# Graph layer kernel: first matrix of the edge network as 64-row halves over VectorE transposes, one-hots that read a PSUM bank, finished nodes in the first matrix's two banks

## The diff under test

Five things are done at once, all in the second layer.

1. The turned scalars are made by DVE (`scalars`, a transpose of 32 by 32 blocks straight to SBUF, two batches ahead) in place of a PE transpose and an ACT copy. The PSUM bank `ps_t` goes.
2. `hidden_layer` then makes four products of 64 rows, two in the upper and two in the lower half of PE's rows, into two banks. The first matrix lies in two tiles of weights instead of four. `silu` becomes two instructions of 256 columns, one a bank, which also put the columns in order; `place_of` changes where a gathered tile lands in its quad.
3. `iota` is copied once to a new PSUM bank, `ps_a` (`numbers`), and the harmonics of each batch are copied there (`harmonics`), before the one-hots read them. Each of the two one-hot instructions now has one input in SBUF and one in PSUM.
4. `features` and `products` lose their bank. They write into the free halves of the two banks of `hidden_layer`. So PE waits for the silu to have read a bank before it writes there for the node tile, and in `hidden_layer`, at `h` = 1, 2 and 3, for ACT to have copied what was written for the node tile.
5. ACT copies the result of `products` to SBUF (`result`, tile `made`), and `finish` on DVE reads it from there.

```diff
-            wfc1 = sb("wfc1", [P, PAIRS, P])
+            wfc1 = sb("wfc1", [P, 2, P])
...
-            scal_t = sb("scal_t", [P, P])
+            scal_t = sb("scal_t", [P, 2, P])
...
-            ps_t = ps("ps_t", [P, 512])
-            ps_h = ps("ps_h", [P, PAIRS, P])
+            ps_h = ps("ps_h", [P, 2, 512])
...
-            ps_f = ps("ps_f", [P, 512])
+            ps_a = ps("ps_a", [P, 512])
...
+            numbers, harmonics = ps_a[:, 0:32], ps_a[:, 32:32 + 4 * BATCH]
+
+            def place_of(v):
+                return v % 2 * 2 + v // 2
...
-                        nc.vector.tensor_tensor(oh, iota[:, 0:32].unsqueeze(1).broadcast_to([P, BATCH, 32]),
+                        nc.vector.tensor_tensor(oh, numbers.unsqueeze(1).broadcast_to([P, BATCH, 32]),
...
+                        reached(dve, s_oh, k)
+                        nc.vector.tensor_copy(harmonics, a4[:, h, :, :].rearrange("p g w -> p (g w)")).then_inc(s_harm, 1)
+                        dve.wait_ge(s_harm, k + 1)
                         nc.vector.tensor_tensor(onehot_sh[:, h, :, :, :], oh.unsqueeze(2).broadcast_to([P, BATCH, 4, 32]),
-                                                a4[:, h, :, :].rearrange("p g (v c) -> p (g v) c", c=4).unsqueeze(3).broadcast_to([P, BATCH, 4, 32]),
+                                                harmonics.rearrange("p (v c) -> p v c", c=4).unsqueeze(3).broadcast_to([P, BATCH, 4, 32]),
                                                 ALU.mult).then_inc(s_oh, 1)
+
+                    def scalars(t, h):
+                        k = t * AHEAD + h
+                        reached(dve, s_h, k - 1)
+                        dve.wait_ge(s_a16[h], (t + 1) * 16)
+                        nc.vector.transpose(scal_t[:, h % 2, :], a16[:, h, :, :].rearrange("p g w -> p (g w)")).then_inc(s_scal_t, 1)
...
-                        nc.vector.scalar_tensor_tensor(y[:, :], ps_f[:, 0:D0], gate[:, 3:4], base[:, :], ALU.mult, ALU.add).then_inc(s_y, 1)
+                        nc.vector.scalar_tensor_tensor(y[:, :], made[:, 0:D0], gate[:, 3:4], base[:, :], ALU.mult, ALU.add).then_inc(s_y, 1)
...
-                        nc.scalar.activation(hidden[:, par, :, :], ps_h[:, :, :], ACT.Silu, scale=0.25).then_inc(s_hid, 1)
+                        for b in range(2):
+                            last = nc.scalar.activation(hidden[:, par, :, b * 64:b * 64 + 64].rearrange("p b (a e) -> p b a e", a=2),
+                                                        ps_h[:, b, 0:2 * P].rearrange("p (a b e) -> p b a e", a=2, b=PAIRS), ACT.Silu, scale=0.25)
+                        last.then_inc(s_hid, 1)
...
+                    def result(i):
+                        reached(act, s_y, i)
+                        act.wait_ge(s_fo, i + 1)
+                        nc.scalar.copy(made[:, :], ps_h[:, 0, 256:256 + OUT]).then_inc(s_fr, 1)
...
-                        for j in range(PAIRS):
-                            last = nc.tensor.matmul(ps_h[:, j, :], wfc1[:, j, :], scal_t[:, :], start=(j == 0), stop=(j == PAIRS - 1))
+                        for a in (0, 2, 1, 3):
+                            rows = slice(a // 2 * 64, a // 2 * 64 + 64)
+                            last = nc.tensor.matmul(ps_h[:, a // 2, a % 2 * P:a % 2 * P + P], wfc1[rows, a % 2, :], scal_t[rows, par, :],
+                                                    start=True, stop=True, tile_position=(a // 2 * 64, 0))
...
-                    def features(i, half):
+                    def features(i, half, k):
+                        reached(pe, s_hid, k)
...
-                            reached(pe, s_y, i)
+                            reached(pe, s_fr, i)
...
-                                hidden_layer(k + 1)
-                            if not last or h < AHEAD - 2:
-                                transposed(t + (h + 2) // AHEAD, (h + 2) % AHEAD)
+                                if tile is not None:
+                                    if h in (1, 2):
+                                        pe.wait_ge(s_fc, tile * 4 + 2 * h)
+                                    if h == 3:
+                                        pe.wait_ge(s_fr, tile + 1)
+                                hidden_layer(k + 1, (h + 1) % 2)
```

More of the change, by code:

```diff
@@ L2186, in gnn_kernel @@
             base = sb("base", [P, D0])
+            made = sb("made", [P, OUT])
             gate = sb("gate", [P, 4])
@@ L2203, in gnn_kernel @@
             s_index, s_hot, s_oh = sem("index"), sem("hot"), sem("oh")
-            s_t, s_scal_t, s_h, s_hid, s_wt = (sem(n) for n in ("t", "scal_t", "h", "hid", "wt"))
+            s_scal_t, s_h, s_hid, s_wt = (sem(n) for n in ("scal_t", "h", "hid", "wt"))
             s_msg, s_m, s_add = sem("msg"), sem("m"), sem("add")
-            s_full, s_clear, s_ft, s_fc, s_fo = (sem(n) for n in ("full", "clear", "ft", "fc", "fo"))
+            s_full, s_clear, s_ft, s_fc, s_fo, s_fr = (sem(n) for n in ("full", "clear", "ft", "fc", "fo", "fr"))
             s_gate, s_y, s_bn, s_var, s_std, s_rstd, s_x2 = (sem(n) for n in ("gate", "y", "bn", "var", "std", "rstd", "x2"))
@@ L2222, in load_scalars @@
                         k = t * AHEAD + h
-                        reached(sp, s_t, k - AHEAD + 1)
+                        reached(sp, s_scal_t, k - AHEAD + 1)
                         sp.dma_start(a16[:, h, :, :], of16[:, bass.ds(k * 2, 2), :]).then_inc(s_a16[h], 16)
@@ L2359, in finish @@
                     def finish(i):
[L2360 to L2361 removed]
+                        dve.wait_ge(s_fr, i + 1)
+                        nc.vector.tensor_scalar(gate[:, 0:1], made[:, D0 + 1:D0 + 2], 1.0, None, ALU.max).then_inc(s_gate, 1)
                         dve.wait_ge(s_gate, i * 4 + 1)
@@ L2386, in iteration @@
                             k = t * AHEAD + h
+                            if not (last and h >= AHEAD - 2):
+                                scalars(t + (h + 2) // AHEAD, (h + 2) % AHEAD)
                             message(t, h, 0)
@@ L2399, in iteration @@
                                 finish(tile)
+                    nc.vector.tensor_copy(numbers, iota[:, 0:32]).then_inc(s_numbers, 1)
+                    scalars(0, 0)
+                    scalars(0, 1)
+                    dve.wait_ge(s_numbers, 1)
                     onehots(0, 0)
@@ L2419, in _ @@
                 def _(act):
[L2420 to L2423, removed]
                     def silu(k, par):
@@ L2462, in iteration @@
                                     features(tile, h - 1)
+                                if h == 3:
+                                    result(tile)
                             if not last or h < AHEAD - 1:
                                 silu(k + 1, (h + 1) % 2)
-                            if not last or h < AHEAD - 2:
-                                transposed(k + 2)
                             if not last:
@@ L2488, in _ @@
                             features(i, half)
+                        result(i)
                         deviation(i)
@@ L2565, in iteration @@
                             if tile is not None:
+                                hidden = k + (1 if last and h == AHEAD - 1 else 2)
                                 if h < 2:
-                                    features(tile, h)
+                                    features(tile, h, hidden)
                                 if h == 2:
-                                    products(tile)
+                                    products(tile, hidden)
                     pe.wait_ge(s_w, WEIGHTS)
@@ L2574, in _ @@
                     pe.wait_ge(s_clean, 1)
-                    transposed(0, 0)
-                    hidden_layer(0)
-                    transposed(0, 1)
+                    hidden_layer(0, 0)
                     iteration(0)
@@ L2587, in _ @@
                         for half in range(2):
-                            features(i, half)
-                        products(i)
+                            features(i, half, BATCHES)
+                        products(i, BATCHES)
         sums_tab = scratch["sums"]
```

37 lines of the change are left out of this document (16 added, 21 removed).

## What the kernel has to compute

```python
# per edge: 16 scalars -> 64 hidden -> 192 weights
h = jax.nn.silu(edge_scalars @ (Wfc1 / sqrt(16)))
w = h @ (Wfc2 / sqrt(64))
w0, w1, w2, w3 = w[:, :64], w[:, 64:128], w[:, 128:160], w[:, 160:192]
e0, e1 = f0[edge_src], f1[edge_src]              # gathered source features
sh0, sh1 = edge_attr_sh[:, :1], edge_attr_sh[:, 1:4]
mid0 = w0 * e0 * sh0
mid1 = w3 * einsum('eum,em->eu', e1, sh1) / sqrt(3)
mid2 = w1[:, :, None] * e0[:, :, None] * sh1[:, None, :]
mid3 = w2[:, :, None] * e1 * sh0[:, :, None]
# mean over the edges of each destination node, then per node
scal, vec = concat(mean(mid0), mean(mid1)), concat(mean(mid2), mean(mid3))
alpha = scal @ Wa * a * inv96
conv = concat(scal @ Wl2_s, einsum('num,uv->nvm', vec, Wl2_v)) * a * inv96
out = layernorm(x + sc + alpha * conv)
```

## The kernel as it stood

| | before |
|---|---|
| median of three runs | 5180.01 us (5175.09 to 5181.54) |
| profiled execution, its own time | 5182.05 us |
| its span | 5180.4 us |
| second layer, first gather to last | 3048.4 to 5131.5 us |
| busy in the whole span | PE 3943.4, DVE 3934.3, POOL 3168.3, ACT 1179.5 us |

### One profiled run, no edit

The page is one execution under the profiler, slowest core; times in us unless marked ns, Lnnn a source line. Parts: engine busy times, 40 slices in busy tenths (PEclk is TensorE's granted clock), DMA queues, the critical chain, the costliest instruction groups (busy, mean ns, idle before and its releaser), DMA issues. The chain is left out here.

```text
span 5180.4 us, 115619 instructions
## 1 busy us (share of the span) xinstructions
PE 3943.4 (76%) x33893; PEld 3103.6 (60%) x33893; DVE 3934.3 (76%) x6917; ACT 1179.5 (23%) x3364; POOL 3168.3 (61%) x3249
## 2 busy tenths in 40 slices
PE   4677777777777778859998877777777777777776
PEld 3455555555555556649987665555555555555554
DVE  8799999999999999747776466666666666666665
ACT  1233333333333333310001221111111111111111
POOL 0577777777777777750000147777777777777774
PEclk8798888888888889879998888888888888888887
DMA  3444444444444444448885233333333333333332
GB/s 118 126 118 114 114 114 115 113 114 114 114 113 115 114 113 127 117 131 275 271 271 184 80 89 72 73 73 73 73 74 74 74 73 72 73 73 73 73 73 49
DMA packets 602395, 572.30 MB, mean 110 GB/s; under 512 B 183060, under 2 KB 491412, under 8 KB 602308
## 3 DMA queue, kind: packets, MB, share of 16 engines
q0 software_dynamic: 150528, 258.71, 18.4%
q1 hardware_dynamic: 414772, 227.28, 17.3%
q10 hardware_dynamic: 37008, 85.28, 5.3%
HBM read 412.44 MB, written 158.52 MB: 110 GB/s over the span
## 5 line engine op out<-in xcount | busy, mean ns | idle before, releaser
L2293 POOL DMA_INDIRECT q_fg<-f,q_index x1568 | 1605.6, 1024 | 493.1 <-issue 476.8
L1026 POOL DMA_INDIRECT messages<-stage,place x1568 | 1507.5, 961 | 617.5 <-issue 443.6
L1328 PEld LDWEIGHTS ps_m<-by_attr,turned 128*128 128x128 f32 x6272 | 1023.0, 213 | 220.2 <-issue 137.6
L1328 PE MATMUL ps_m<-by_attr,turned 128*128 128x160 f32 x6272 | 1124.5, 337 | 10.4 <-DVE by_attr L1118 6.5
L2512 PE MATMUL q_ps_w<-q_wfc,q_hidden 64*128 64x192 f32 x3136 | 420.1, 390 | 385.8 <-DVE q_prod L2336 384.3
L2525 PE MATMUL q_ps_m<-q_prod,q_onehot_sh 128*32 128x160 f32 x12544 | 622.3, 350 | 68.9 <-DVE q_sums L2350 68.2
L1237 ACT COPY stage<-ps_m 128x320 f32<-128x320 f32 x784 | 344.9, 441 | 1319.5 <-PE ps_m L1328 1316.8
L2334 DVE TENSOR_TENSOR q_prod<-q_ps_w,q_fg 128x256 f32<-128x256 f32 x784 | 295.8, 419 | 445.9 <-DMA q_fg<-f,q_index 382.8
L2525 PEld LDWEIGHTS q_ps_m<-q_prod,q_onehot_sh 128*32 128x32 f32 x12544 | 419.2, 126 | 244.1 <-DVE q_sums L2350 160.8
L2512 PEld LDWEIGHTS q_ps_w<-q_wfc,q_hidden 64*128 64x128 f32 x3136 | 288.3, 212 | 456.2 <-DVE q_prod L2336 409.3
L1118 DVE STREAM_TRANSPOSE by_attr<-by_node 128x2048 f32<-128x2048 f32 (+1 forms) x294 | 547.9, 1915 | 2.7 <-ACT by_node L1212 2.7
(11 more groups left out here) (245 smaller groups left out, 4334.8 us busy)
## 6 DMA issues: line engine op xcount, KB each, us to landing
nat<-in_edge_attr SPq DMA_DIRECT2D x392, 256.0 KB
rows_in<-messages ACTq DMA_DIRECT2D x208, 324.0 KB, 3.4
rows_in<-messages SPq DMA_DIRECT2D x208, 324.0 KB, 3.4
messages<-stage,place POOLq DMA_INDIRECT x1568
q_fg<-f,q_index POOLq DMA_INDIRECT x1568
messages<-zeros ACTq DMA_DIRECT2D x49, 324.0 KB, 2.2
q_a<-in_edge_attr SPq DMA_DIRECT2D x196, 64.0 KB
xw<-in_x SPq DMA_DIRECT2D x98, 80.0 KB
```

What stands on the lines that cost most here:

```text
L1026: nc.gpsimd.indirect_dma_start(out=msgs, out_offset=bass.IndirectOffsetOnAxis(ap=place[:, r, k:k + 1], axis=0), in_=stage[:, r, k, :], in_ ...
L1328: last = nc.tensor.matmul(ps_m[g % BANKS][:, k % 2 * D0:k % 2 * D0 + D0], turned[:, r, half, k * P:(k + 1) * P], by_attr[:, r, k, :, half] ...
L2293: nc.gpsimd.indirect_dma_start(out=fg[:, i, v, :], out_offset=None, in_=f_tab, in_offset=bass.IndirectOffsetOnAxis(ap=index[:, i // 2, i % ...
```

## Measured

Faster: a run takes 2.2% less time than it did.

The changed kernel has a median of 5064.18 us (5061.96 to 5068.00, eight runs), the kernel before, run beside it, 5179.53 us (5171.38 to 5188.92, eight runs). The ratio is 0.9778, with a 95% interval from 0.9767 to 0.9789: 109 to 121 us faster. The forecast was 5071 us.

A forecast was written before the change was run, and what follows sets the result against it. POOL's own gather pace was taken to bound the second layer. From 5182.05 us, 122.3 of holds came off, 12 of residue and 1 at the end were added: 5072.8, forecast as 5071 us for the median; range 5054 to 5115.

The forecast's parts named there:

- The residue of 12 us: Gathers still held by the node tile's DVE instructions: 9 us for the `clear`, 3 for the result and normalisation.
- a coin toss: Whether the next gather begins just within the `clear` of each node tile: 18 us if so, 9 taken.
- Part 2: DVE's added transpose and copy to PSUM: 0.50 us a batch, hidden, cost 0, bounds 0 and +49 us.
- The cover: DVE's slack per iteration, its need of 36.8 us against the gathers' new pace of 40.0: 3.2 us.
- Part 3: First matrix on PE as halves, 0.61 us instead of 1.16; PE saves some 0.8 us a batch, gain 0.
- Part 4: PE's new waits for ACT's copies in `hidden_layer`: cost 0, other bound 221 us.
- Part 5: After the last gather, two node tiles each get a copy of 162 columns: +1 us, bounds 0 and +2.
- The sum: Profiled execution's 5182.05 us - 122.3 + 12 + 1 = 5072.8 us, forecast as 5071 us for the median.
- A: Rival, 12%: the `clear`, result and normalisation each catch a gather in every node tile, 41 us; time 5100 us.
- B: Rival, 8%: DVE becomes the second layer's bound, at about 41 us an iteration; time about 5120 us.
- C: Rival, 6%: something else about the one-hots holds the gathers, so POOL stays as it is; time 5181 us.
- D: Rival, 4%: PE's granted clock falls to a mean of 0.55 in the second layer; slower, 5243 us.

The follow-up runs named there:

- three_gathers: The changed kernel with the fourth gather of each quad left out, so part of the output is missing: 4849.01 us, ratio 0.9360 to the kernel before.
- after_again: The changed kernel measured once more, with nothing altered: 5065.73 us, ratio 0.9778 to the kernel before.
- sbuf_large: The changed kernel with only the large one-hot reading two SBUF tensors again, without the copy of the harmonics: 5169.16 us, ratio 0.9991 to the kernel before.
- sbuf_small: The changed kernel with only the small one-hot reading two SBUF tensors again: 5068.05 us, ratio 0.9795 to the kernel before.
- dve_one_more: The changed kernel with one more DVE copy of 384 numbers from PSUM a batch: 5062.41 us, ratio 0.9774 to the kernel before.
- clear_psum: The changed kernel with the zero that the `clear` copies taken from PSUM: 5057.50 us, ratio 0.9766 to the kernel before.
- dve_three_more: The changed kernel with three more DVE copies of 384 numbers from PSUM a batch: 5260.23 us, ratio 1.0138 to the kernel before.
- no_holds: Only the DVE transposes and PSUM-reading one-hots of the change, plus the `clear`'s zero and the result `y` in PSUM: 5056.12 us, ratio 0.9746 to the kernel before.

## Looking back

### Why the prediction was right, point by point

- **The bound is POOL's own pace.** Shown: a quarter of the gathers less takes 217 us off (`three_gathers` against `after_again`), 102 us more of DVE's work costs nothing.
- **A gather begun while DVE reads two SBUF tensors is held to that instruction's end, plus 0.81 us.** Shown by `sbuf_large` and `sbuf_small`. All 122.0 us of the one-hots' holds went.
- **The residue of 12 us.** Its size was about right and its split nearly so: the `clear` took 8.1 us where the sum had 9, the result 2.5 (3.5 in `after_again`) of the 3 for both others. That the `clear`'s share came so close is in part luck: it was half of a coin toss, and the holds fell out at 27 to 32 gathers and 6.9 to 8.3 us in three profiles of the changed kernel, at 17 and 4.4 us in `dve_one_more`. The step that failed is the normalisation: I had it as one more instruction that holds a gather. It can be one (10 gathers in `clear_psum`), but it held none in after. Behind a `clear` that has held a gather it was held itself, 0.2 us in 31 tiles. The prediction treated the hold as one-way.
- **Part 2, DVE.** 304 + 195 ns and 34 ns of wait are 0.53 us a batch, against 0.50: the copy hit exactly, the transpose of 128 columns was mis-sized by 35 ns, as a line drawn through sizes of 1024 and 2048 columns says little about the fixed part. Hidden, as forecast. The cover was sized at 3.2 us an iteration, from a need of 36.8. The runs bracket it: `three_gathers` gives a need of 35.3 and so 4.7 us of cover, `dve_three_more` 43.65 - 12 x 0.533 = 37.3 and so 2.7 us. The wait for gathers is 182 us, not about 150.
- **Part 3, PE.** The first matrix was to take 0.61 us. In the timeline of PE it takes 0.71 to 0.72:

```profile
3997.16 0.71 PE L2520 MATMUL q_ps_h<-q_scal_t,q_wfc 64*128 64x128 f32 x8 [0.38 <-ACT q_tb L2466]
...
3998.13 0.92 PE L2530 MATMUL q_ps_w<-q_wfc,q_hidden 64*128 64x192 f32 x8 [0.25 <-DVE q_prod L2350]
...
4006.95 0.72 PE L2520 MATMUL q_ps_h<-q_scal_t,q_wfc 64*128 64x128 f32 x8 [0.25 <-ACT q_made L2472]
```

  Scaling the 0.92 us by columns left out what doesn't shrink with them. PE saves 114.5 / 196 = 0.58 us a batch, not 0.8. Worth nothing, as forecast.
- **Part 4, PE's new waits.** 18.7 and 16.4 us in all, and hidden: the second matrix at 3998.13 still waits last for the message, and the kernel without the waits takes the same time.
- **Part 5, the end.** 50.3 us against 48.9: 1.4 us, where I had 1.
- **The sum.** On the profiled executions it said 109.3 us; they differ by 106.9, and would by 111.6 without the 3 ns by which this execution's POOL DMAs were longer everywhere. The medians differ by 115.3 us, 7 us more than the forecast had. Little of these 7 us comes from the layer: the sum has 2083.1 - 122.3 + 12 = 1972.8 us from the first gather to the end of the last, and the three profiles of the changed kernel have 1976.1, 1972.4 and 1970.3. Ahead of the layer the first gather was at 3048.5 us in the one profile of before, and lies between 3038.7 and 3046.9 in all thirteen others, though the code ahead of the layer's block is the same. Whether the change shortens it or that profile was a long one isn't shown.
- **The rivals.** A fell: the three instructions of a node tile hold some 10 us, not 41, since the gathers do not fall in step with them (see 4001.05, where one begins 0.04 us into the `clear` and takes 0.95). B fell with DVE's 182 us of slack; `dve_three_more` shows what it would have looked like. C fell with the one-hots. D fell: the granted clock is 0.85 in the stretch, it was 0.86.

### What to carry to other kernels

Where GpSimd issues DMAs back to back and sets the pace, look at the distribution of their durations and not at the mean alone: a few that take up to twice the median, each ending a fixed time after the same VectorE instruction, are a hold. One input of that instruction moved to PSUM removes it, even where a copy of 195 ns must be added or the instruction becomes slower, as long as VectorE has slack. Afterwards ask which other VectorE instructions with two SBUF inputs, or SBUF-to-SBUF copies, now meet the DMAs, and leave savings on engines that wait anyway to the end.

### What the runs showed of the hardware

- The exclusion works in both directions. A gather begun 0.06 us into the 0.49 us `clear` took 1.24 us; a normalisation begun 0.31 us after such a gather's release took 0.58 us, not 0.36.
- The edge of a hold is sharp. In before the 17 gathers begun up to 43 ns into line 2322 weren't held (0.94 to 0.95 us), and all 165 begun between 48 ns and 1.05 us into it ended 0.81 to 0.83 us after it. Where the gather wasn't held DVE was, a little: at 4001.05 it took 0.95 us, and the `clear`, begun at 4001.01, took 0.56 us.
- With the copy there is a second place in the gather. In `dve_one_more` seven `clear` instructions began 0.38 to 0.51 us after a gather's start and lengthened that gather, to between 0.99 and 1.11 us; the seven begun 0.54 to 0.70 us after it were lengthened themselves, to between 0.56 and 0.72 us; those begun 0.04 to 0.25 us, or 0.84 us and more, after it did neither. The `tensor_tensor` has no such place: in `sbuf_large` 14 large one-hots began 0.48 to 0.55 us after a gather had, and all these gathers took 0.94 to 0.95 us. Which access of the gather lies in either place isn't shown.
- All POOL DMAs of one execution can be 3 ns longer than those of another, in both layers alike (949 and 963 ns against 946 and 960): 4.7 us a layer that no code explains. `no_holds` and `dve_three_more` have the longer pair too, the other eleven traces here the shorter.
- A copy of 644 numbers by DVE takes 490 ns from SBUF and 820 ns from PSUM. Only the quick one holds POOL.
- When the bound moves from POOL to DVE, the end of the layer grows as well: 50.3 us after the last gather with POOL as the bound, 74.2 and 81.5 us with DVE.
